# Applying the gate before the norm's factor: one multiply on VectorE, one on GpSimd

**Profile.** How to read it: one execution, slowest core, us unless ns; L and a number is a source line. 1 busy time by engine, 2 the same in 40 slices (tenths; PEclk the granted TensorE clock), 3 DMA queues, 4 the chain that set the end, 5 groups by cost and what they waited for, 6 DMA issues and landing times.

```text
span 1485.6 us, 38191 instructions
## 1 busy us (share of the span) xinstructions
PE 1411.2 (95%) x15004; PEld 1137.8 (77%) x15004; DVE 1124.7 (76%) x1991; ACT 1062.7 (72%) x2144; POOL 700.3 (47%) x619
## 2 busy tenths in 40 slices
PE   5689999999999999999999999999987999999996
PEld 3458888888888888898888889798874556767666
DVE  5578999999999999999999999999856621312215
ACT  6467878888787888878788887878654646465551
POOL 0535555455455555445554544555315535354440
PEclk9789999999999999999999999999998999999998
DMA  3000102021110202111020212202042111212100
GB/s 117 1 1 24 39 22 58 9 52 30 30 37 24 58 8 53 27 34 37 23 58 2 59 23 38 37 24 44 9 107 47 54 36 37 72 36 72 36 1 29
DMA packets 100999, 55.90 MB, mean 38 GB/s; under 512 B 74572, under 2 KB 93016, under 8 KB 100824
## 3 DMA queue, kind: packets, MB, share of 16 engines
q1 hardware_dynamic: 100824, 53.47, 15.1%
HBM read 35.62 MB, written 1.05 MB: 25 GB/s over the span
## 4 chain that ended last, share of the span: by engine, by line
PE 87%; DVE 5%; issue 2%; ACT 2%; POOL 2%; DMA 2%; POOLq 0%; SPq 0%; DVEq 0%; ACTq 0%
PE bank L387 11%; PE bank L1341 11%; PE bank L1324 10%; PE bank L542 6%; PE bank L588 5%; PE bank L529 5%; PE bank L559 4%; PE bank L577 4%; PE bank L568 3%; PE bank L469 3%; PE bank L477 3%; PE bank L485 3%; PE bank L437 2%; PE bank L413 2%; PE bank L438 2%
## 5 line engine op out<-in xcount | busy, mean ns | idle before, releaser
L878 DVE SCALAR_TENSOR_TENSOR con<-bank,taps,con 128x1022 f32<-128x1022 f32 (+2 forms) x192 | 245.2, 1277 | 13.2 <-ACT con L657 8.6
L1663 POOL TENSOR_TENSOR h<-h 128x512 f16<-128x512 f32 x120 | 142.5, 1192 | 159.8 <-ACT h L1441 147.4
L1034 POOL TENSOR_TENSOR gl<-const_sb,gc 128x512 f16<-128x512 f32 x128 | 129.7, 1040 | 141.7 <-DVE gc L888 84.3
L387 PE MATMUL bank<-x,qkv 128*128 128x512 f16 x768 | 184.6, 392 | 10.5 <-DVE con L878 10.2
L1440 ACT ACTIVATE h<-bank,b 128x512 f32<-128x512 f32 x120 | 82.5, 688 | 119.2 <-PE bank L1324 116.2
L1324 PE MATMUL bank<-y,w 128*128 128x512 f16 x720 | 162.8, 385 | 1.9 <-ACT h L1441 1.4
L1341 PE MATMUL bank<-w,h 128*128 128x256 f16 x1440 | 160.0, 273 | 0.0
L1341 PEld LDWEIGHTS bank<-w,h 128*128 128x128 f16 x1440 | 140.8, 98 | 18.5
L387 PEld LDWEIGHTS bank<-x,qkv 128*128 128x128 f16 x768 | 73.3, 100 | 93.1 <-issue 12.9
L936 DVE TENSOR_TENSOR X<-X,bank 128x512 f16<-128x512 f16 x192 | 129.3, 680 | 14.4 <-PE bank L477 12.7
L1324 PEld LDWEIGHTS bank<-y,w 128*128 128x128 f16 x720 | 70.1, 99 | 90.5 <-ACT h L1441 8.2
(11 more groups left out here) (221 smaller groups left out, 3927.8 us busy)
## 6 DMA issues: line engine op xcount, KB each, us to landing
w<-in_w SPq DMA_DIRECT2D x24, 640.0 KB, 4.5
w_qkv<-in_W_qkvz SPq DMA_DIRECT2D x16, 512.0 KB, 3.9
w_z<-in_W_qkvz SPq DMA_DIRECT2D x16, 256.0 KB, 2.8
w_out<-in_W_out SPq DMA_DIRECT2D x16, 256.0 KB, 3.0
Z<-in_xT SPq DMA_DIRECT2D x2, 512.0 KB, 5.4
y<-in_x SPq DMA_DIRECT2D x1, 1024.0 KB, 7.8
sqo<-oo SPq DMA_TRANSPOSE x64, 3.1
out_dram<-y SPq DMA_DIRECT2D x8, 128.0 KB, 1.8
```

Source lines behind the costliest of these rows:

```text
L387: last = mm(bank[:, b], qkv16[:, w, a, t * P:(t + 1) * P], x16[:, x, a, b * S:(b + 1) * S], start=(a == k == 0), stop=(a == HT - 1 and k = ...
L878: stt(out=out, in0=bank[:, 0:B, 0:S - k], scalar=taps[:, par, t, TAPS - 1 - k:TAPS - k], in1=out, op0=ALU.mult, op1=ALU.add).then_inc(tap_ ...
L1034: last = tt(gl[:, g % 2, k].rearrange("p (m r) d -> p m r d", m=2), upper.unsqueeze(1).unsqueeze(1).broadcast_to([P, 2, R, P]), gc[:, par, ...
L1663: tt(h16[:, n % 2, 1, t, at], h32[:, k % H32], h16[:, n % 2, 0, t, at], ALU.subtract).then_inc(h_low, 1)
```

**Starting point.**

- time, median of 3 (lowest to highest): 1487.13 us (1484.58 to 1488.78)
- the profiled execution: its time, its span: 1487.57 us, 1485.6 us
- TensorE busy: 1411.2 us, 95%
- VectorE busy: 1124.7 us, 76%
- ScalarE busy: 1062.7 us, 72%
- GpSimd busy: 700.3 us, 47%
- granted TensorE clock, mean: 0.98

**Computes.**

```python
# B, S, H = 2, 512, 256; 16 key heads, 2 value heads each, width 128
qkvz = x @ W_qkvz                       # q, k, v and z of every head
q, k, v = conv (4 taps) + silu, q and k normalised
for t:                                  # gated delta rule, state 128x128 per value head
    S = S * exp(g_t);  S = S + k_t (v_t - k_t S) beta_t;  out_t = q_t S
xn = out * rsqrt(mean(out * out, -1) + eps) * norm_w
gated = silu(z) * xn
x = layernorm(x + gated @ W_out)
x = layernorm(x + ffn(x))               # router, 12 experts, 256 -> 640 -> 256
```

**Modification.** The four groups of a head are now multiplied by `zs` on VectorE, one operation of 512 columns each, without waiting for `rso`: they wait for the squares of the outputs to have been taken. GpSimd then multiplies each group by `rso` in a new step, run at the place of "high" in ORDER, and ScalarE's high part waits for that step. In ORDER, the low part of group 1 moves from ahead of its "high" entry to just behind it. The test in `steps_of` is written with a constant, GATE_WALK, of -2.

```diff
-    (0, "z", 2), (0, "low", 0), (0, "low", 1), (0, "oT", 3),
-    (1, "y", (4, 1)), (0, "weigh", 1), (1, "p", (5, 0)), (1, "turn", (3, 1)),
-    (2, "proj", 3), (1, "p", (4, 1)), (0, "high", 1), (2, "kT", 0),
+    (0, "z", 2), (0, "low", 0), (0, "oT", 3), (1, "y", (4, 1)),
+    (0, "weigh", 1), (1, "p", (5, 0)), (1, "turn", (3, 1)), (2, "proj", 3),
+    (1, "p", (4, 1)), (0, "high", 1), (0, "low", 1), (2, "kT", 0),
...
+GATE_WALK = -2
...
-    if w > -DEEP:
+    if w != GATE_WALK:
...
         def weigh(n, par, g):            # ScalarE, step "high"
-            act.wait_ge(gated, 4 * n + g + 1)
+            act.wait_ge(oo_scaled, 4 * n + g + 1)
...
         def weigh(n, par, g):            # VectorE
-            if g == 0:
-                dve.wait_ge(rso_ready, n + 2)
+            dve.wait_ge(sq_out, CH * n + 2 * (g % 2) + 2)
             is_free(dve, n, ("z", g))
-            for j in range(4):
-                u = 4 * g + j
-                last = stt(out=oo[:, u], in0=oo[:, u], scalar=rso[:, u:u + 1], in1=zs[:, u],
-                           op0=ALU.mult, op1=ALU.mult)
-            last.then_inc(gated, 1)
+            tt(oo[:, 4 * g:4 * g + 4], oo[:, 4 * g:4 * g + 4], zs[:, 4 * g:4 * g + 4], ALU.mult).then_inc(gated, 1)
...
+        def scaled_outputs(n, par, g):   # GpSimd, step "high"
+            pool.wait_ge(rso_ready, n + 2)
+            pool.wait_ge(gated, 4 * n + g + 1)
+            tt(oo[:, 4 * g:4 * g + 4], oo[:, 4 * g:4 * g + 4], rso[:, 4 * g:4 * g + 4].unsqueeze(2).broadcast_to([P, 4, P]),
+               ALU.mult).then_inc(oo_scaled, 1)
...
         def power(n, par, _):            # GpSimd
             pool.wait_ge(sum_done, 5 * n + 5)
-            if after(n, 1):
-                pool.wait_ge(gated, 4 * n)
...
-                   "low": low_outputs, "power": power})
+                   "high": scaled_outputs, "low": low_outputs, "power": power})
```

More of the change, by code:

```diff
@@ L225, in attention @@
         "proj_full", "tap0_done", "tap_done", "silu_done", "sq_done", "rs_ready"))
+    oo_scaled = sem("oo_scaled")
     scaled = sem("scaled")
```

**Estimate beforehand.** The prediction took TensorE to set the pace in the attention, with VectorE a close second. VectorE's relief and TensorE's delay per head about cancel, the last head adds about 1 us: plus 1 us, 1488 us, range 1477 to 1501.

**After the run.** Run time went up by 0.79%.

| | before | after |
|---|---|---|
| median time | 1486.66 us | 1498.91 us |
| lowest to highest | 1484.58 to 1488.78 | 1495.66 to 1499.90 |
| span of the profiled execution | 1485.6 us | 1498.1 us |
| VectorE busy, whole span | 1124.7 us | 1100.6 us |
| GpSimd busy, whole span | 700.3 us | 775.3 us |

The ratio is 1.0079, 95% interval 1.0067 to 1.0092: slower by 12.25 us.

A forecast was written before the change was run, and what follows sets the result against it.

The forecast's parts named there:

- likeliest case: Whole kernel: time within 0.3% of the kernel before the change, chance 0.38; point forecast 1488 us.
- VectorE's saving: VectorE's gating in the attention: 0.4 us less per group, 1.6 us per head, at most 26 us, little reaching the time.
- ScalarE's high part starts later: First group of each head: ScalarE's high part waits some 0.8 us longer for GpSimd, delaying the evacuation behind it equally.
- the sum per head: Attention heads: TensorE loses a few tenths of a microsecond per head, about what VectorE's shorter work returns.
- VectorE's relief: VectorE in each head: sixteen short operations removed, giving back about the few tenths of a microsecond that TensorE loses.
- the last head, where nothing overlaps: End of the attention: the longer chain through GpSimd adds about 1 us.
- The strongest way to the other side: ScalarE's in-order waits reach TensorE in full at two of four groups, 0.8 us each over 16 heads: about 1510 us.
- the lost time on VectorE alone: VectorE's all-SBUF products: part of the gain can be lost while GpSimd works; one such product took 1.05 us.

**Why the prediction was wrong on its likeliest case, and what held.**

The forecast was 1488 us, no change as the likeliest case; measured were 1498.91 us against 1486.66, slower by 0.8%, inside the range of 1477 to 1501 but near its upper end. To slower by over 0.3% the prediction gave a chance of 0.33.

**The main cause.** GpSimd's multiplication by the norm's factor holds up ScalarE, which works its queue in order, at the float16 high parts of the first two groups of each head (0.72 and 0.47 us). The bank evacuations that stand behind them end late, and TensorE, which sets the pace, starts two products per head late: 0.31 and 0.32 us, so that a head takes 66.00 instead of 65.38 us. Over fifteen heads that is 9.3 of the 12.25 us; the last head, 1.2 us longer, adds to it. Without the multiplication in any group a head takes 65.39 us and the kernel 1484.73 us; with it in the first two groups alone 66.00 and 1495.56 us; in the last two alone 65.38 and 1487.94 us. With all four multiplications kept, and only ScalarE's two high parts placed further back in its queue, both late starts vanish and the kernel takes 1491.57 us; of the loss that is left there, 0.29 us per head comes from a new late start further on.

The Trainium skill, page "PSUM — Partial Sum Buffer", section "Engine vs sequencer instructions", calls the queues of ScalarE, VectorE and GpSimd strict FIFOs. The trace agrees: ScalarE's evacuation of z waited behind the high part of 757.53 and began at 758.07.

**That VectorE's saving is worth little held.** VectorE's saving was put at 0.4 us per group and measures 0.45 (a group holds VectorE for 0.60 us instead of 1.05). In a head inside the attention it is worth nothing: with the multiplication on GpSimd left out, VectorE had its relief and a head kept its 65.39 us, since TensorE was busy 797 of 800 us to begin with. This run gained 1.4 us on the whole, just clear of the noise (ratio 0.9976 to 0.9999). In the one traced execution of each kernel the power of the last head came 45.11 us after the one before it instead of 46.33, which may be where it lies; no run shows that by itself.

**That ScalarE's high part starts later, and the evacuation behind it by as much, held.** Forecast were 0.8 us for the first group; measured are 0.72 us of waiting, and the evacuation ends 0.74 us later, counted from the start of the projection. The multiplication, sized at 1.16 us by the low part, took 1.04. One reading was off without effect: before the change ScalarE's high part started at 749.29, which is 0.03 us after VectorE's group ended (749.26) and not 0.1.

**The step that failed is the sum per head.** The late evacuation was put at a few tenths of a microsecond of TensorE's time, "about what VectorE's relief gives back". The first half fits the first group alone, 0.31 us, and left out the second group, which adds another 0.32: by the trace, because GpSimd does the low part of the first group (1.49 us) before it multiplies the second. No run changed that order alone. The second half was wrong: nothing is given back, since relief of an engine that TensorE does not wait for can't pay for a delay of one that it does wait for. So the sum is 0.62 us per head, not zero.

**That the last head, where nothing overlaps, becomes about 1 us longer held:** 1.2 us, from its power to the last product with W_out.

**The strongest way to the other side had the mechanism and missed the size.** In it ScalarE's waits of 0.8 us reach TensorE in full at two of the four groups, 1510 us. It is two groups, but 0.31 and 0.32 us: before the change the first evacuation ended at 750.90 (750.31 + 0.59) and the product that needs it started at 751.43, 0.53 us later. After it that distance is 0.10 us, so of the 0.74 us by which the evacuation is late 0.43 was absorbed.

**What misleads in the trace after.** VectorE's longest new wait is 1.48 us for the residual's high part. With the multiplication in the last two groups alone it is there in full, and a head keeps its 65.38 us.

**What to carry to other kernels.**

Before a step is handed to an idle engine, look at what stands behind its consumer in the consumer's in-order queue: here 0.72 us of waiting at a step whose result was not needed at once held up an evacuation that the pacing engine needed at once. Measure each hand-over by the slack of the next thing behind it (here 0.53 us between the end of an evacuation and the product that needs it), not by the load of the engine that takes the work, and don't set busy time saved on an engine that the pacing one does not wait for against delay caused on one that it does wait for. A new wait in a trace is a cost only if the pacing engine starts something later; comparing the starts of its instructions, counted from a common point of one head, shows the two places.

**What the runs showed of the hardware.**

In these traces VectorE's gate (its multiplication by the silu of z), a product of two operands in SBUF, and GpSimd's operations on the outputs lengthen each other, and the one that begins second pays. With the multiplication left out, GpSimd's low part began at 749.87 and took its usual 1.16 us, and VectorE's gate, begun at 750.49, took 1.09 us instead of 0.68. With the change VectorE's gate began first, at 758.03, and took 0.68 us, and GpSimd's low part, begun at 758.24, took 1.49 us. Over all heads of the changed kernel the 15 low parts that began inside a gate took 1.40 to 1.49 us, the other 49 took 1.15 to 1.17. The prediction had expected the lost time on VectorE alone; in the changed kernel GpSimd paid, and the multiplication for which ScalarE waited stood right behind that low part. In the kernel with ScalarE's two high parts further back VectorE paid again: its gates of the last two groups took 1.83 us instead of 1.28. By the trace the 0.29 us per head left there comes from that.

The Trainium skill, page "SBUF — State Buffer", section "Who interferes with whom", says that a VectorE instruction with two SBUF inputs contends with a GpSimd instruction that reads SBUF, and that the order of issue decides which of them blocks. Both runs agree, with about 0.4 and 0.3 us on the one that came second.
